# Two expert-weight loads issued at other places of ScalarE's order, in an attention and mixture-of-experts kernel

### Which function is being tuned?

```python
x = _layernorm(x + _attn(x, x, x, ..., causal=True), ln1_g, ln1_b)
x = _layernorm(x + _attn(x, ctx, ctx, ..., causal=False), ln2_g, ln2_b)
# _moe(x):
topw, topi = jax.lax.top_k(softmax(xf @ rw + rb), 2)
topw = softmax(topw)
combine = zeros((T, 8)).at[arange(T)[:, None], topi].add(topw)
h = gelu(einsum('td,edf->etf', xf, w1) + b1[:, None, :], approximate=False)   # w1: (8, 256, 1024)
eo = einsum('etf,efd->etd', h, w2) + b2[:, None, :]                           # w2: (8, 1024, 256)
out = einsum('etd,te->td', eo, combine)
x = _layernorm(x + out, ln3_g, ln3_b)
```

### What does the change do?

The letters `B` for tiles 0 and 1 stay. That for tile 2 moves 12 letters forward, to just behind `W` (`w_split`) and ahead of the store `s` and the copy `r` of the last stage. The fourth `B`, for tile 3, is gone: w1 of tile 3 is issued where those of tiles 4 to 8 already are, behind the second gelu half of the tile three before it (here tile 0). With it goes the wait on `up_done` in `t_weights`, which only tile 3 used.

```diff
@@ ORDER
-    "udpdA3rpt2NADWsrNA2lU2so2lt2n3NBn4onUBhVYyUnonNZn3qnqnena3U2YR2wuZMahyMq2dYR2qwAuq2M2AHNAwudqUwuUd2PZtNtotot"
+    "udpdA3rpt2NADWBsrNA2lU2so2lt2n3Nn4onUhVYyUnonNZn3qnqnena3U2YR2wuZMahyMq2dYR2qwAuq2M2AHNAwudqUwuUd2PZtNtotot"
@@ all_work
-    work += [Item("t_weights", t=j) for j in range(RING1 + 1)]
+    work += [Item("t_weights", t=j) for j in range(RING1)]
@@ scalar, t_weights
                     e.wait_ge(ej_ok, 1)
-                    if it.t >= RING1:
-                        e.wait_ge(*up_done(it.t - RING1))
                     weights1(it.t)
                     if it.t < RING2:
                         weights2(it.t)
@@ scalar, t_up
                     half_gelu(it.t, it.at, bank).then_inc(taken[it.bank], 1)
-
-                    if it.at == 1 and 0 < it.t < NFIRST - RING1:
+                    if it.at == 1 and it.t + RING1 < NFIRST:
                         weights1(it.t + RING1)
```

### What did one profiled run look like?

The page is one execution under the profiler, slowest core; times in us unless marked ns, Lnnn a source line. Parts: engine busy times, 40 slices in busy tenths (PEclk is TensorE's granted clock), DMA queues, the critical chain, the costliest instruction groups (busy, mean ns, idle before and its releaser), DMA issues.

```text
span 763.7 us, 14561 instructions
## 1 busy us (share of the span) xinstructions
PE 720.2 (94%) x4969; PEld 483.5 (63%) x4969; DVE 498.4 (65%) x1376; ACT 369.6 (48%) x749; POOL 286.6 (38%) x558
## 2 busy tenths in 40 slices
PE   6889999999999999999998898999999999999984
PEld 4443434545464455555563676898999999999941
DVE  4679788688766877755766744365656666666436
ACT  3335466665657666677733355433323233332313
POOL 8305522543653553534733223212323322332114
PEclk9999999999999999999986998999999999999997
DMA  8964421243254022315017872686999999999755
GB/s 273 288 146 121 133 78 52 77 126 127 61 151 124 13 60 83 91 46 138 16 58 274 237 223 69 192 272 221 316 337 341 325 340 349 331 335 338 239 180 166
DMA packets 95154, 140.29 MB, mean 184 GB/s; under 512 B 11855, under 2 KB 81077, under 8 KB 92597
## 3 DMA queue, kind: packets, MB, share of 16 engines
q1 hardware_dynamic: 76357, 107.86, 44.8%
q10 hardware_dynamic: 15072, 22.02, 8.8%
q0 software_dynamic: 3648, 9.45, 3.5%
HBM read 110.65 MB, written 28.65 MB: 182 GB/s over the span
## 4 chain that ended last, share of the span: by engine, by line
PE 74%; issue 9%; DVE 7%; DMA 5%; POOL 3%; ACT 1%; DVEq 0%; SPq 0%; ACTq 0%; POOLq 0%
PE out_acc L984 12%; PE score_pair L961 10%; PE work L932 9%; PE score_pair L855 8%; PE work L849 7%; PE work L906 6%; PE work L1008 4%; PE score_pair L849 3%; DVE neg_part_max L1472 3%; PE work L855 3%; PE work L918 2%; PE work L992 2%; PE work L935 2%; DMA arena<-parts_scratch 1%; PE out_acc L849 1%
## 5 line engine op out<-in xcount | busy, mean ns | idle before, releaser
L1472 DVE TENSOR_REDUCE neg_part_max<-work 128x1 f32<-128x512 f32 (+4 forms) x368 | 213.3, 625 | 66.3 <-PE work L935 35.7
L1244 ACT ACTIVATE arena<-score_pair 128x1024 f32<-128x1024 f32 (+2 forms) x224 | 178.8, 839 | 76.6 <-PE score_pair L961 75.4
L932 PE MATMUL work<-arena 96*128 96x77 bf16 (+4 forms) x640 | 118.2, 277 | 10.1 <-ACT arena L1207 2.7
L961 PE MATMUL score_pair<-arena 99*128 99x512 bf16 (+2 forms) x448 | 105.8, 342 | 2.0 <-DMA arena<-negmax_scratch 1.6
L984 PE MATMUL out_acc<-arena 128*32 128x512 f32 (+4 forms) x896 | 104.6, 521 | 0.8 <-DVE arena L1492 0.8
L1904 POOL DMA_INDIRECT chosen_scratch<-arena,scatter_rows x36 | 35.4, 985 | 178.1 <-DVE arena L1404 177.1
L855 PE MATMUL score_pair<-arena 128*128 128x256 f32 x432 | 97.6, 379 | 0.0
L932 PEld LDWEIGHTS work<-arena 96*128 96x128 bf16 x640 | 49.2, 98 | 74.1 <-issue 30.2
L1960 POOL TENSOR_SCALAR_AFFINE_SELECT arena<-arena 128x256 f32<-128x256 f32 x128 | 51.5, 410 | 117.8 <-ACT arena L1244 116.6
L1177 ACT ACTIVATE arena<-work,expert_b_cols 128x128 f32<-128x128 f32 x180 | 51.1, 369 | 84.9 <-PE work L849 79.8
L849 PE MATMUL work<-arena 128*128 128x128 f32 x720 | 88.1, 280 | 0.3 <-issue 0.3
(11 more groups left out here) (257 smaller groups left out, 962.5 us busy)
## 6 DMA issues: line engine op xcount, KB each, us to landing
arena<-in_L_xattn_e_w SPq DMA_DIRECT2D x54, 1024.0 KB, 6.2
arena<-parts_scratch SPq DMA_DIRECT2D x24, 768.0 KB, 5.8
arena<-in_L_xattn_e_w ACTq DMA_DIRECT2D x18, 1024.0 KB
parts_scratch<-arena_more SPq DMA_DIRECT2D x24, 384.0 KB, 2.6
parts_scratch<-arena_more SPq DMA_DIRECT2D x24, 256.0 KB, 3.0
parts_scratch<-arena_more SPq DMA_DIRECT2D x24, 128.0 KB, 2.9
residual<-in_x SPq DMA_DIRECT2D x4, 512.0 KB, 7.9
tokens_scratch<-residual SPq DMA_DIRECT2D x2, 1024.0 KB, 4.8
```

Source lines behind the costliest of these rows:

```text
L932: m = pe.matmul(bank[:, j * it.w:(j + 1) * it.w], qa[st.half(it.g)][0:R_S, h, n0:n0 + P], k, start=True, stop=not it.last)
L961: m = pe.matmul(st2[pair][0:rows, j, 0:w], k, qa[st.half(it.g)][0:R_M, h, skip:QG], start=True, stop=True)
L1244: act_e.activation(pt[buf][0:rows, :, 0:w], st2[pair][0:rows, :, 0:w], ACT.Exp, scale=float(HD) ** -0.5).then_inc(pair_taken[pair], 1)
L1472: dve.tensor_reduce(pm[:, it.at, it.t, it.h0:it.h0 + it.nh], bank[:, 0:it.nh * it.w].rearrange("p (j k) -> p j k", j=it.nh), AX.X, ALU.max ...
```

### What were the times without the change?

| | us |
|---|---|
| median of 3 runs | 765.39 (762.47 to 767.55) |
| the profiled execution, its own time | 765.39 |
| its span in the trace | 763.7 |
| PE busy | 720.2 (94%) |
| DVE busy | 498.4 (65%) |
| ACT busy | 369.6 (48%) |
| POOL busy | 286.6 (38%) |

### What was predicted before the run?

The prediction took the kernel around the change to be bound by TensorE's instruction order, broken only by short waits, none for weights. Terms: 2 + 0.5 + 0.5 - 1 = +2 us on 765.4, or 767.4; predicted 767 us, range 761.5 to 772.

### Did it help?

Slower: a run takes 0.63% more time than it did.

The changed kernel takes 770.33 us (median of 11 runs, 766.8 to 773.11) against 764.66 us (11 runs, 762.47 to 767.55). The ratio is 1.0063, 95% interval 1.0042 to 1.0086: slower by 0.4 to 0.9%, or 3.2 to 6.6 us. The profiled execution took 768.74 us, its span is 767.0 us.

What follows compares the result with a forecast made beforehand.

Steps and rivals of the forecast that it cites:

- The weights gate nothing, so earlier weights gain nothing.: Tile 2's first up-product (449.48 us) starts without idle, so earlier w1(2) and w1(3) can remove no TensorE wait by itself.
- The moved megabyte pushes back store and read by up to 3.0 us, less what drains while the store settles; taken as 2 us.: Last stage's projections: one MB at 344 GB/s, issued just ahead, delays their store and read up to 3.0 us; taken 2.
- ScalarE's issue ahead of its rounding copy costs half a microsecond.: ScalarE's rounding copy at 422.96, which the store needs, may come after the early issue: some half a microsecond.
- A longer idle costs half a microsecond more of half clock.: TensorE's idle before 432 us was followed by half clock; a longer idle may cost another half microsecond.
- Clearing 433 to 445 us gives back 1 us at most.: 433 to 445 us gets free of two MB, but TensorE waits there for no transfer: 1 us back at most.
- Sum +2 us, predicted 767 us.: Whole kernel: 2 + 0.5 + 0.5 - 1 = +2 us on 765.4, or 767.4; predicted 767 us, 761.5 to 772.

### Why the prediction held in direction and missed in size

**Main cause.** The change issues the 1 MB w1 matrix of tile 2 ahead of a read on which TensorE is about to wait (5.1 us ahead in the profiled execution), and its bytes go through the DMA engines first. In the profiled pair TensorE's wait for the read of the last stage's projections grew from 1.46 to 7.08 us, by 5.62 us. In all the changed execution lost 4.66 us from where the orders differ: 1.2 us more, most of it lower clock, came on top, and 2.1 us came back later. Tile 3's matrix added to the wait: with the read so late it was issued only 0.06 us behind it, and 0.99 MB of it moved before the read landed. With tile 2's load alone moved the kernel was 0.50% slower (interval 0.28 to 0.73), with tile 3's alone 0.11% (-0.11 to 0.33), with both moved forward but behind the read's issue 0.04% (-0.18 to 0.25). This last kernel differs from the changed one in the place of one letter, and its interval doesn't meet that of the full change (0.42 to 0.86%). Over eight traces the read's duration follows the order of the issues:

| kernel | matrix, read issued at | store to read | read | TensorE's wait | ratio |
|---|---|---|---|---|---|
| before | behind | 4.24 | 5.70 | 1.46 | 1 |
| both matrices cut to an eighth, late | behind | 5.46 | 5.58 | 2.56 | 1.0003 |
| tile 3 alone early | 429.48, 427.26 | 5.29 | 5.64 | 2.37 | 1.0011 |
| both early, behind the read | 428.01, 426.62 | 6.04 | 5.93 | 3.49 | 1.0004 |
| an eighth of tile 2 early | 424.90, 426.26 | 4.21 | 5.9 at most | none | 1.0021 |
| tile 2 early, behind the copy | 422.77, 424.23 | 4.31 | 7.70 | 3.53 | 1.0029 |
| tile 2 early | 422.19, 423.85 | 4.51 | 9.23 | 5.26 | 1.005 |
| changed kernel | 422.36 (tile 3: 427.51), 427.45 | 7.52 | 8.21 | 7.08 | 1.0063 |

Point by point:

- *The weights gate nothing, so earlier weights gain nothing.* Right: the product with w1 of tile 2 began without idle in both traces (449.48 and 454.77 us).
- *The moved megabyte pushes back store and read by up to 3.0 us, less what drains while the store settles; taken as 2 us.* The mechanism is right, this term was mis-sized, and it is the step that failed. TensorE's wait grew by 5.62 us in the pair. From the first store issue to the landing of the read 15.74 us passed against 9.94, 5.8 us more: 3.28 us more from store to read and 2.51 us more in the read. Nothing drained in a free gap: while the last 0.13 MB of the store was moved (424 to 427.4 us), 0.86 MB of the matrix went by. And two matrices were in the way, not one: tile 3's, which the prediction had 4 us behind the read, was issued 0.06 us behind it and moved 0.99 MB beside it. Two matrices of 1.05 MB at 344 GB/s are 6.1 us. The 5.8 us fit that, but loosely, since the kernels with no whole matrix ahead of the read took 9.94 to 11.97 us for the same stretch. With tile 2 alone early the store was not delayed (4.51 us) and the read took 3.5 us more; issued behind the rounding copy the matrix made it 2.0 us longer. So one matrix ahead costs 2.0 to 3.5 us on the read alone, around the 3.0 us of its bytes at 344 GB/s (438 to 440 us had a higher rate, 363 GB/s, which makes it 2.9).
- *ScalarE's issue ahead of its rounding copy costs half a microsecond.* Not shown. With an eighth of the matrix issued there the kernel was 0.21% slower (0.00 to 0.42), which allows for zero or for more, and with the whole matrix issued ahead of the copy it was 0.50% slower against 0.29% behind it, a difference within the noise. Both point to a small cost without settling it. The prediction also misread what the copy is for: it began at 422.96 in the kernel before, when the three issues of the first store had ended (422.88), so it feeds the second store, not the one whose read TensorE waits for.
- *A longer idle costs half a microsecond more of half clock.* It cost 0.99 us: granted clock 0.50 in the windows from 436 to 442 us and 0.64 in the next, where the kernel before had 0.50 only from 434 to 436 and 0.66 in the next. Then 1.62 us came back, as the half-clock stretch behind a later idle of 2.3 us was shorter; this giving back was not foreseen, and without such returns (2.1 us in all) the miss would have been larger.
- *Clearing 433 to 445 us gives back 1 us at most.* With 1.75 MB left out there, the time was the same (-0.22 to +0.27%): no gain seen, and 1 us can't be excluded.
- *Sum +2 us, predicted 767 us.* Right side and inside the range, but the measured loss is +5.7 us by the medians and 3.2 to 6.6 us by the interval.

What stays open: how the 7.52 us from store to read in the one profiled execution of the changed kernel divide. SyncE's second store issue took 1.65 us there against 0.48 before, for a reason that no run shows; with tile 3 alone early it also took 1.65 us, and store to read was 5.29 us with no matrix among the store. That leaves some 2.2 us for the matrix, from one execution each. Open too is how much tile 3's matrix costs in time: it moved beside the read in the changed kernel, but the difference between 0.50 and 0.63% is within the noise.

The Trainium skill, page "DMA: Bandwidth & Descriptors", section on queues, rings and completion order, has each DMA engine take turns between its queues packet by packet. The changed kernel's trace agrees where the two issues were 0.06 us apart: from 430 to 435.7 us, 273 packets of SyncE's queue (the read, then the second store) went by to 249 of ScalarE's. Where they were further apart the traces don't look like even turns. With both matrices behind the read, 507 packets of SyncE's queue went by from 429 to 432.5 us to 5 of ScalarE's, whose transfer was issued at 428.01, 1.4 us behind the read. With tile 2 alone early, 1.7 us ahead of the read, it was 164 of ScalarE's to none of SyncE's in the 2.15 us from the read's issue. There, what was issued first went first; no run shows what decides between the two.

### What carries over to other kernels?

A prefetch that no one waits for can still cost its full transfer time if it is issued just ahead of a small transfer that is waited for: one megabyte issued 1.5 to 1.7 us ahead made the read 2.0 to 3.5 us longer here. Issued 1.4 to 2.2 us behind the same read it left the read alone, and the time was the same within the noise; the read after it was issued later (11.6 us behind its store with both loads moved, 5.3 before), but no engine waited for that one. Right behind is not enough: issued 0.06 us behind the read, a megabyte moved beside it. So place bulk loads a microsecond or two behind the issue of the critical transfer, check that they stay there when that transfer slips, and charge a bulk load ahead of it with bytes over rate, in full. Compare several executions before giving a store's or a read's latency a cause: the store here varied by 1.8 us with nothing changed ahead of it.

### What did the runs show of the hardware that was not expected?

- How two queues of different engines shared the DMA engines depended on how far apart the transfers were issued. A megabyte issued 1.4 us behind a 768 KB read, on another queue, left its duration at 5.93 us (5.70 before) and had moved 0.02 MB at 432.5 us, just before the read landed; issued 1.7 us ahead of it, it made it 9.23 us. Issued 0.06 us behind the read, it moved 0.99 MB before the read landed.
- An idle of TensorE was paid twice in these traces, as a wait and as a stretch of half clock behind it. 16 products of line 849 took 2.66 us behind a wait of 1.46 us and 3.27 us behind one of 7.08 us, with the granted clock at 0.50 for part of the first and most of the second. The cost did not grow with the idle alone: behind a wait of 3.49 us they took 3.58 us, behind one of 5.26 us 2.64 us. In the one trace without a wait there the granted clock stayed at 1.00 from 432 to 438 us.
- The half-clock stretches of one part of the program shifted with its timing: the product with w2 at 465 us took 5.17 us before and 4.19 us after (both behind an idle of 2.3 us), which gave back 1 us of what the earlier stretch had lost.
